# A reordered head: the first expert mixture in banks of its own, weight preparation behind it

**Profile.** How to read it: one execution, slowest core, us unless ns; L and a number is a source line. 1 busy time by engine, 2 the same in 40 slices (tenths; PEclk the granted TensorE clock), 3 DMA queues, 4 the chain that set the end, 5 groups by cost and what they waited for, 6 DMA issues and landing times. The chain is left out here.

```text
span 452.5 us, 11414 instructions; the slowest of 8 cores (447.1 to 452.5 us)
## 1 busy us (share of the span) xinstructions
PE 382.0 (84%) x3691; PEld 286.8 (63%) x3691; DVE 225.0 (50%) x682; ACT 245.2 (54%) x876; POOL 160.5 (35%) x224
## 2 busy tenths in 40 slices
PE   4997569988996999699887739896979999989996
PEld 3973355656865676565565527554658888777675
DVE  2114546665556467455776284555532433454354
ACT  1225347887766788567672222565416754866322
POOL 5214104867544456526863020252203111332020
PEclk9799656999999999689989969995997999999999
DMA  7930003122255264121000000000000000000000
GB/s 171 182 111 1 1 17 76 32 65 49 48 140 141 54 187 106 32 54 41 3 1 1 1 1 1 1 3 1 2 1 3 2 1 3 3 3 1 1 25 23
DMA packets 20536, 18.01 MB, mean 40 GB/s; under 512 B 7552, under 2 KB 15552, under 8 KB 20224
## 3 DMA queue, kind: packets, MB, share of 16 engines
q1 hardware_dynamic: 17600, 13.10, 12.7%
q10 hardware_dynamic: 2880, 4.19, 2.9%
HBM read 7.32 MB, written 2.62 MB: 22 GB/s over the span
## 5 line engine op out<-in xcount | busy, mean ns | idle before, releaser
L1476 POOL TENSOR_TENSOR latent_p<-latent_p,latent_rinv 128x512 f32<-128x512 f32 (+1 forms) x96 | 83.7, 900 | 80.8 <-DVE latent_rinv L1344 80.8
L1419 ACT ACTIVATE latent_p<-bank,latent_nmax 128x128 f32<-128x128 f32 (+3 forms) x128 | 67.4, 540 | 18.6 <-DVE latent_nmax L1339 18.1
L1339 DVE TENSOR_REDUCE latent_nmax<-bank 128x1 f32<-128x384 f32 (+3 forms) x88 | 54.5, 636 | 26.4 <-PE bank L1553 25.9
L1551 PE MATMUL bank<-latent_stack,q_stack 128*128 128x128 f32 (+3 forms) x128 | 53.2, 466 | 16.8 <-ACT latent_p L1419 7.6
L1795 POOL TENSOR_TENSOR local_p<-local_p,local_rinv 128x256 f32<-128x256 f32 x32 | 19.8, 619 | 84.6 <-DVE local_rinv L1843 83.9
L1563 PE MATMUL bank<-ident,latent_p 128*128 128x128 f32 x320 | 45.0, 283 | 4.9 <-POOL latent_p L1476 3.1
L1943 ACT ACTIVATE local_p<-bank,local_nmax 128x65 f32<-128x65 f32 x128 | 38.6, 325 | 11.5 <-DVE local_nmax L1838 11.5
L1427 ACT COPY latent_pT<-bank 128x512 f32<-128x512 f32 x56 | 32.4, 593 | 21.9 <-PE bank L1563 21.5
L1551 PEld LDWEIGHTS bank<-latent_stack,q_stack 128*128 128x128 f32 x128 | 27.4, 216 | 26.5 <-issue 26.2
L1563 PEld LDWEIGHTS bank<-ident,latent_p 128*128 128x128 f32 x320 | 36.5, 147 | 7.8 <-issue 7.5
L371 PE MATMUL bank<-expert_w,moe_xnT 128*128 128x512 f32 x64 | 34.3, 629 | 3.0 <-DVE x_res L236 1.5
(11 more groups left out here) (238 smaller groups left out, 751.2 us busy)
## 6 DMA issues: line engine op xcount, KB each, us to landing
q_stack<-q_high SPq DMA_DIRECT2D x56, 64.0 KB, 2.0
q_stack<-q_low SPq DMA_DIRECT2D x56, 64.0 KB, 2.0
Wqk<-in_L_attn_w_qkv SPq DMA_DIRECT2D x2, 512.0 KB
products_per_g<-fold_buf ACTq DMA_DIRECT2D x1, 1024.0 KB, 5.3
rows_per_h<-products_per_g ACTq DMA_DIRECT2D x1, 1024.0 KB, 6.2
products_per_h<-fold_buf ACTq DMA_DIRECT2D x1, 1024.0 KB, 4.2
x_res<-in_L_attn_x_bld SPq DMA_DIRECT2D x2, 256.0 KB, 4.4
expert_w<-in_L_ffn_expert_w SPq DMA_DIRECT2D x1, 512.0 KB, 6.9
```

Source lines behind the costliest of these rows:

```text
L1339: nc.vector.tensor_reduce(self.nmax[:, u % 2, j0:j1], self.scored(u, beat), AX.X, ALU.max, negate=True).then_inc(self.mx.sem, 1)
L1419: nc.scalar.activation(self.p[:, u % self.PBUFS, j, 0:n], self.scored(u, beat)[:, j - j0, :], ACT.Exp, bias=self.nmax[:, u % 2, j:j + 1], ...
L1476: last = nc.gpsimd.tensor_tensor(pu, pu, bc(self.rinv[:, u % 4, j:j + 2], 2, end - start), ALU.mult)
L1551: nc.tensor.matmul(bank[:, j - j0, :], self.qS[:, (b * NG + g) % 2, j, qb * P:(qb + 1) * P], self.latS[:, b, 0:(qb + 1) * P], start=True, ...
```

**Starting point.**

| what | value |
|---|---|
| measured time, median of 3 (lowest, highest) | 456.64 us (455.65, 458.41) |
| span of the profiled execution, slowest core | 452.5 us (cores: 447.1 to 452.5) |
| PE / PE weight load / DVE / ACT / POOL busy share of the span | 84% / 63% / 50% / 54% / 35% |
| PE busy in 0 to 20 us, in stretches of 5 us | 2.20, 2.61, 3.70, 5.00 us |
| PE busy in 40 to 60 us, in stretches of 5 us | 2.88, 1.08, 4.54, 0.55 us |
| granted TensorE clock in 5 to 25 us, in stretches of 5 us | 1.00, 0.57, 0.75, 1.00 |
| granted TensorE clock in 45 to 65 us, in stretches of 5 us | 0.82, 0.50, 0.84, 0.50 |
| first query projection starts | 50.46 us |
| first scores of the attention start | 59.94 us |

**Computes.**

```python
x = L0_attn_x_bld                                   # (16, 512, 128), two batches of 512 tokens on each core
x = x + 0.5 * _L0_ffn_ref(_layernorm(x), gate_w, gate_b, expert_w, expert_b)     # the head: mixture of 8 experts
x = x + _L0_attn_ref(_layernorm(x), Wq, Wkv_down, Wk_up, Wv_up, Wout)            # latent attention, causal
x = x + 0.5 * _L0_ffn_ref(_layernorm(x), ...)                                    # the mixture again
x = x + 0.5 * _L1_ffn_ref(_layernorm(x), ...)                                    # prototypes
x = x + _L1_attn_ref(_layernorm(x), ...)                                         # local attention
x = x + 0.5 * _L1_ffn_ref(_layernorm(x), ...)

def _L0_ffn_ref(inputs, gate_w, gate_b, expert_w, expert_b):
    gate_logits = jax.nn.softmax(x @ gate_w + gate_b, axis=-1)
    selected = (gate_logits >= THRESHOLD).astype(x.dtype)
    weights = gate_logits * selected
    weights = weights / jnp.where(wsum == 0, jnp.ones_like(wsum), wsum)
    for e in range(E):
        out = out + weights[:, e:e + 1] * (x @ expert_w[e] + expert_b[e])

def _L0_attn_ref(x_bld, Wq, Wkv_down, Wk_up, Wv_up, Wout):      # 16 heads of 64, latent of 32
    q = einsum('bld,dhk->blhk', x, Wq); latent = einsum('bld,dc->blc', x, Wkv_down)
    k = einsum('blc,chk->blhk', latent, Wk_up); v = einsum('blc,chk->blhk', latent, Wv_up)
    attn = softmax(where(causal, einsum('bqhd,bkhd->bhqk', q, k) / sqrt(HD), neg_inf))
    return einsum('bqhd,hdo->bqo', einsum('bhqk,bkhd->bqhd', attn, v), Wout)
```

**Change tried.**

- In the first mixture each half of the experts of a token tile gets a bank out of all eight; VectorE alternates between two token tiles as it adds the low experts.
- The preparation leaves the ticks: six of its ten groups (formerly eleven; keys and values are now transposed as one) are issued behind the mixture's ticks, four behind the transposition of the next norm. The scores wait for what they need, and no longer for all of it ahead of the norm. The filler matmuls of the head are removed, except for the first nine.
- The loads of the latent weights are counted on semaphores of their own and the keys' and values' come first.
- ScalarE runs an exponential of one column at the start of the head, and another at the start of the local stage.
- The statistics of the next norm are taken token tile by token tile.
- Of the first query stack only the first 256 of 512 queries are copied by ScalarE and VectorE, the others by DMA; the scores of unit 2 wait for them.

```diff
 class MoeHead:
-    LOW_AT, HIGH_AT, LOW_OUT, HIGH_OUT, PAIR_AT, ADD_AT = (27, 41, 52, 56), (34, 40, 47, 54), (29, 46, 53, 57), (34, 40, 47, 56), (41, 43, 56, 57), (57, 57, 62, 62)
+
+    LOW_AT, HIGH_AT, TURN_AT, BIAS_AT = (18, 20, 30, 34), (19, 21, 33, 35), 29, 32
+    LOW_OUT, LOW_GAP, BIAS_OUT = (28, 29, 40, 41), 2, 38
+    WT_OUT, HIGH_OUT, PAIR_AT, ADD_AT = 30, (32, 34, 36, 38), (40, 41, 44, 45), (42, 43, 46, 47)
+    MIXED, BIASED = (7, 8, 16, 17), 9
+    LOW_BANK, HIGH_BANK = (0, 2, 4, 1), (1, 3, 5, 3)
...
-    WARM = (1, 1, 5, 2)
-    LOW_AT, HIGH_AT, LOW_OUT, HIGH_OUT, PAIR_AT, ADD_AT = (26, 44, 50, 59), (33, 41, 47, 55), (31, 46, 54, 61), (37, 44, 49, 55), (43, 51, 53, 59), (48, 53, 59, 64)
+    WARM = (0, 1, 5, 2)
+    LOW_AT, HIGH_AT, TURN_AT, BIAS_AT = (26, 44, 50, 59), (33, 41, 47, 55), 29, 36
+    LOW_OUT, LOW_GAP, BIAS_OUT = (31, 46, 54, 61), 1, 38
+    WT_OUT, HIGH_OUT, PAIR_AT, ADD_AT = 31, (37, 44, 49, 55), (43, 51, 53, 59), (48, 53, 59, 64)
+    MIXED, BIASED = (4, 9, 13, 17), 5
...
+    def low_bank(self, use, k):
+        return self.m.banks[MoeHead.LOW_BANK[k]] if use == 0 else self.m.side[0]
+
+    def high_bank(self, use, k):
+        return self.m.banks[MoeHead.HIGH_BANK[k]] if use == 0 else self.m.side[1]
...
+            alternate = int(self.on(use).LOW_GAP == 2 and (e > 0 or k % 2 > 0))
+            if mix.count - alternate > 0:
+                dve.wait_ge(mix.sem, mix.count - alternate)
+            nc.vector.scalar_tensor_tensor(xk, self.low_bank(use, k)[:, e * D:(e + 1) * D], w[:, k, e:e + 1], xk,
                                            ALU.mult, ALU.add).then_inc(mix.sem, 1)
             mix.step()
 
...
-        def experts(k, half, signal):
-            nc.tensor.matmul(m.side[half], self.xnT[:, k * P:(k + 1) * P], m.expert_w[:, half * L:(half + 1) * L],
+        def experts(use, k, half, signal):
+            nc.tensor.matmul(self.high_bank(use, k) if half else self.low_bank(use, k), self.xnT[:, k * P:(k + 1) * P], m.expert_w[:, half * L:(half + 1) * L],
                              start=True, stop=True).then_inc(signal.sem, 1)
...
-            elif t == 29:
+            elif t == self.on(use).TURN_AT:
                 pe.wait_ge(self.w_done.sem, self.w_done.at(use))
                 nc.tensor.transpose(m.side[1][:, 0:P], self.w[:, :, :].rearrange("p k e -> p (k e)"),
                                     m.ident[:, :]).then_inc(self.wt_ps.sem, 1)
-            elif t == 36:
+            elif t == self.on(use).BIAS_AT:
                 pe.wait_ge(self.wt_sb.sem, self.wt_sb.at(use))
-                pe.wait_ge(self.mix.sem, self.mixed(use, 0))
                 if use == 0:
                     pe.wait_ge(m.expert_b_loaded, 16 * NT)
+                else:
+                    pe.wait_ge(self.mix.sem, self.mixed(use, 0))
                 nc.tensor.matmul(m.side[0], self.wT[:, :], m.expert_b[:, :, :].rearrange("p k o -> p (k o)"),
                                  start=True, stop=True).then_inc(self.bias_ps.sem, 1)
             for k in range(NT):
                 if t == self.on(use).LOW_AT[k]:
-                    if k:
-                        pe.wait_ge(self.mix.sem, self.mixed(use, k - 1) + (k == 1))
+                    if use == 0:
+                        if k == 0:
+                            pe.wait_ge(*m.first_loaded)
+                        elif k == 3:
+
+                            pe.wait_ge(self.parts.sem, self.parts.at(0, 1))
+                    elif k:
+                        pe.wait_ge(self.mix.sem, max(self.mixed(use, k - 1), self.biased(use)))
                     else:
                         keep_warm(nc, m, m.side[0], self.WARM[use])
-                        if use == 0:
-                            pe.wait_ge(*m.first_loaded)
-                    experts(k, 0, self.y_low)
+                    experts(use, k, 0, self.y_low)
                 if t == self.on(use).HIGH_AT[k]:
-                    if k:
+                    if use == 0:
+                        if k == 3:
+
+                            pe.wait_ge(self.parts.sem, self.parts.at(0, 2))
+                    elif k:
                         pe.wait_ge(self.parts.sem, self.parts.at(use, k))
                     else:
 
                         pe.wait_ge(self.wt_sb.sem, self.wt_sb.at(use))
-                    experts(k, 1, self.y_high)
+                    experts(use, k, 1, self.y_high)
...
-    PE_AT = (17, 19, 21, 21, 30, 32, 33, 39, 42, 53, 61)
-    WARM_FIRST, WARM = 9, (5, 3, 4, 0, 0, 6, 8, 0, 3, 0, 2)
-    ACT_AT = (18, 27, 28, 28, 31, 36, 36, 49, 57, 58, 65)
+    WARM_FIRST = 9
+    BANK = (7, 0, 2, 5, 6, 1, 7, 6, 2, 1)
+    BEFORE = 6
+    MIXTURE_PE, MIXTURE_ACT = 36, 40
...
-            (self.wq0.rearrange("p c n -> p (c n)"), a["Wq0"].rearrange("d h k -> d (h k)")),
-            (self.wku.rearrange("p c n -> p (c n)"), a["Wk_up"].rearrange("d h k -> d (h k)")),
-            (self.wvu.rearrange("p c n -> p (c n)"), a["Wv_up"].rearrange("d h k -> d (h k)")),
-            (self.wo0, a["Wout0"].rearrange("h k o -> (h k) o").rearrange("(c p) o -> p c o", p=P)),
-            (m.Wdown[:, :].rearrange("d (r c) -> d r c", c=LD), bc(a["Wkv_down"], 1, HG)),
+            (self.wku.rearrange("p c n -> p (c n)"), a["Wk_up"].rearrange("d h k -> d (h k)"), self.kv_loaded),
+            (self.wvu.rearrange("p c n -> p (c n)"), a["Wv_up"].rearrange("d h k -> d (h k)"), self.kv_loaded),
+            (self.wq0.rearrange("p c n -> p (c n)"), a["Wq0"].rearrange("d h k -> d (h k)"), self.q_loaded),
+            (self.wo0, a["Wout0"].rearrange("h k o -> (h k) o").rearrange("(c p) o -> p c o", p=P), self.o_loaded),
+            (m.Wdown[:, :].rearrange("d (r c) -> d r c", c=LD), bc(a["Wkv_down"], 1, HG), self.down_loaded),
...
-        self.all_latent, self.all_proto = (self.latent_loaded, 16 * len(self.latent_loads)), (self.proto_loaded, 16 * len(self.proto_loads))
-        self.transposes = [(self.T0q[:, q:q + 4, :], [self.wq0[:, c, :] for c in range(q, q + 4)], self.all_latent) for q in (0, 4)]
-        self.transposes += [(self.T0k, [self.wku[:, c, :] for c in range(NC)], self.all_latent),
-                            (self.T0v, [self.wvu[:, c, :] for c in range(NC)], self.all_latent)]
-        self.proto_transposes = [(m.protoT[:, :], [self.protos], self.all_proto),
-                                 (m.BT[:, :, :], [self.Bn[:, c, :] for c in range(NR // P)], self.all_proto),
-                                 (m.AT[:, :, :], [self.An[:, c * P:(c + 1) * P] for c in range(NR // P)], self.all_proto)]
+        all_proto = (self.proto_loaded, 16 * len(self.proto_loads))
+        self.transposes = [(self.T0kv, [w[:, c, :] for w in (self.wku, self.wvu) for c in range(NC)], (self.kv_loaded, 32))]
+        self.transposes += [(self.T0q[:, q:q + 4, :], [self.wq0[:, c, :] for c in range(q, q + 4)], (self.q_loaded, 16)) for q in (0, 4)]
...
+        def group(n):
+            act.wait_ge(self.made, n + 1)
+            if n < 3:
+                copy_transposes(n, self.transposes[n])
+            elif n < 5:
+                copy_queries(n, n - 3)
+            elif n < 7:
+                copy_outputs(n, n - 5)
+            else:
+                copy_transposes(n, self.proto_transposes[n - 7])
+        return group
+
+    def scalar(self, act, side):
+        nc, m = self.nc, self.m
+        act.wait_ge(self.ident_ready, 1)
+        nc.scalar.activation(m.table[:, :], m.ident[:, 0:1], ACT.Exp)
+        side.tick(self.MIXTURE_ACT)
+        group = self.scalar_groups(act)
+        for n in range(self.BEFORE):
+            group(n)
...
+    def tensor_groups(self, pe):
+
+        nc, m, moe = self.nc, self.m, self.m.moe
...
+        def group(n):
+            if n == 0:
+                pe.wait_ge(moe.wt_sb.sem, moe.wt_sb.at(0))
+                transpose(n, self.transposes[n])
+            elif n in (1, 2):
+                pe.wait_ge(moe.mix.sem, moe.mixed(0, n - 1))
+                transpose(n, self.transposes[n])
+            elif n == 3:
+                pe.wait_ge(moe.parts.sem, moe.parts.at(0, 3))
+                pe.wait_ge(self.copied, 3)
+                queries(n, 0)
+            elif n == 4:
+                pe.wait_ge(moe.mix.sem, moe.biased(0))
+                queries(n, 1)
+            elif n == 5:
+                pe.wait_ge(moe.mix.sem, moe.mixed(0, 3))
+                pe.wait_ge(self.o_loaded, 16)
+                outputs(n, 0)
+            elif n == 6:
+                outputs(n, 1)
+            else:
+                pe.wait_ge(self.copied, (5, 3, 6)[n - 7])
+                transpose(n, self.proto_transposes[n - 7])
+        return group
+
+    def tensor(self, pe, side):
+        nc, m = self.nc, self.m
         pe.wait_ge(self.ident_ready, 1)
-        keep_warm(nc, m, self.bank(0), self.WARM_FIRST)
-        for t in range(len(m.first_side) + 1):
-            for n in range(self.groups):
-                if self.PE_AT[n] == t:
-                    if n < 4:
```

(114 more changed lines are left out.)

44 lines of the change are left out of this document (17 added, 27 removed).

**After the run.** Run time went down by 4.5%.

The kernel with the change took 435.55 us (median of 4; 434.37 to 436.29) against 456.44 us for the kernel before (median of 4 on the same chip). The ratio is 0.9547, with a 95% interval of 0.9519 to 0.9575: 4.5% faster, some 20.9 us. The profiled execution took 435.42 us; its slowest core (core 0) has a span of 433.8 us.

The account below looks back on a forecast made before the run. The prediction took the head as bound by order and waits, not work. Saving 20 us up to the first scores and giving back 1 us made 456.6 - 20 + 1 = 437.6 us; it said 437.5, within 431 to 446 us.

Parts of the forecast that it names:

- The way to end slower that the prediction named: First stack's DMA half and queued stacks late, or TensorE at lower clock through early attention: over 20 us lost, some 460 us.

**Why the prediction was right, and which of its steps missed.**

The prediction was 437.5 us within 431 to 446 us, and the kernel took 435.55 us instead of 456.44 us. **The main cause is the mixture of experts in the head: from the gate weights to the sums of the next norm it took 24.9 us before and 11.6 us after (medians of the cores), 13.3 of the 20.9 us.** To the mixture's own last addition it is 23.8 and 11.1 us. Little of its work went: the expert products, ScalarE's four times 1.14 us and VectorE's 16 additions are all still there, though the additions take 4.6 us in all instead of 6.8 us, since they alternate between two token tiles. What went above all is waits and what stood between the products. Two groups of changes were measured:

- The preparation of weights, and fillers with it, stood between the mixture's ticks. With all preparation of the old kernel put behind the mixture and its fillers taken out, still in two banks, the mixture took 17.1 us and the kernel 446.7 us against 455.3 us. The two were not moved apart: ahead of the first high experts that ScalarE scaled, the old kernel ran 3.65 us of fillers and some 5 us of preparation.
- All low halves shared one bank and all high halves another. With the new kernel put back into two banks the mixture took 17.0 us, and the kernel was 1.6% (7.2 us) slower than the new one. TensorE and VectorE took turns at the bank, 3.1 us for each token tile. This run also took back the order of the products and VectorE's alternation, so its 5.4 us in the mixture are the price of all three, and the share of the banks alone was not measured. In the new kernel the mixture's end is set by GpSimd (from 21.03 to 27.85 us it waits for no other engine) and no longer by the turns at the bank. The Trainium skill, "PSUM — Partial Sum Buffer", Terms, says that a write by TensorE and a read by ScalarE or VectorE may not meet in the same bank and quadrant. The traces agree as far as they can: in both two-bank kernels TensorE waits until VectorE has read the bank out (0.98 to 1.20 us each time), and no run here lets them meet.

Point by point:

1. *The gate 4.7 us earlier, at 15.5 us, from a table load moved off the path (1.3 us) and a copy that no longer stands before the exponentials (3.5 us).* Right, in both terms: 20.62 to 16.07 us. With the old kernel's preparation moved and its fillers gone, the gate gained 3.43 us; with the early table loads taken out of the new kernel it lost 1.22 us. The Trainium skill, "ScalarE: Activation LUTs", What ACT_TABLE_LOAD costs, gives about 1283 ns for the load, and every trace here has 1.28 us. The same section adds a drain of about 1380 ns to each switch; here the copy behind the load began 0.01 to 0.02 us after the load's end, so none is seen on this path.
2. *The mixture over 17.5 us earlier, at 26.5 us.* Right: its last addition ends 17.29 us earlier, at 27.16 us (medians of the cores). But the prediction laid ScalarE's 6.92 us of idling to preparation alone, and part of what TensorE did then was fillers.
3. *The preparation comes back between mixture and projection, and the first query projection starts near 34 us, 16.5 us earlier.* Right in kind, too good by 1.3 us: 35.68 us, 15.2 us earlier. The two query groups and the output groups ran in part at the lower clock (0.68 and then 0.50 of full in 28 to 38 us). The output groups took 1.92 us each, where the kernel before, at 1.00 there, needed 1.06 us.
4. *The first scores near 40 us, 6 us behind the first projection instead of 9.5 us: 1.8 us from the halved copies and 1.5 us from projections at a higher clock.* This is the step that missed: 43.50 us, 7.8 us behind the projection. Of the 3.1 us by which the saving fell short of 20 us (it was 16.9 us), 1.3 us come from point 3 and 1.8 us from here. The term for the clock was worth next to nothing: the query projection took 2.08 us after and 2.04 us before, both at 0.50 of full clock, and ScalarE's copies began 4.0 us behind the projection's start instead of 4.3 us (slowest cores). The prediction gave no reason for a higher clock. TensorE was busy throughout 30 to 38 us on every core and had the lower level on every core. With 15 fillers put into the preparation the clock was 1.00 there and the projection took 1.10 us. The copies were sized rightly (3.30 us on ScalarE where 3.2 us was put down), but with them halved the last wait is VectorE's chain: its copies 2.39 us, the lowering of the latent stack 1.39 us and the copy of the latents (lat) 0.29 us.
5. *1 us given back behind the first scores by late preparation copies and by 16 DMA issues; the rest only moves.* Missed, to the other side: 16.9 us were saved at the first scores and 20.9 us at the end, so some 4 us were gained there. Up to the local stage the milestones show 3.4 us of it. Of these, 1.20 us lie in units 0 and 1 (the first two blocks of 128 queries), whose 256-wide scores met the upper clock (0.36 instead of 0.56 us) on four of eight cores, before on two. Another 2.15 us lie between unit 2 and the local stage's first copy. There the early table load of the local stage accounts for 1.28 us, a term that the prediction left out although it was in the diff: before, the load stood directly ahead of that copy on all eight cores. Without both early loads the local stage's copy came 2.96 us later and the gate only 1.22 us later. The remaining 0.9 us, and what was gained behind the local stage's start, stay open. No row of TensorE up to 80 us, on any core, puts a wait down to a DMA. The way to end slower that the prediction named leaned on a gap of 10 us from the first scores to unit 2; it was 8.6 us before and 7.4 us after.

So it is partly luck that 437.5 us came so close to 435.55 us: by the end the saving was some 3 us too small at the first scores and some 5 us larger than said behind them, and these two errors have opposite signs. The large terms, points 1 and 2, were sound.

What the halved stack is worth at the end stays open within the measurement: with the whole stack copied by the engines the first scores came 1.48 us later, unit 2 only 0.46 us later, and the ratio to before, 0.9606 (0.9529 to 0.9682), can't be told from 0.9547. What is shown is the way in which the head start shrank: with the whole stack copied by the engines the 256-wide scores of unit 1 took 0.36 us on seven of eight cores (granted clock 0.93 on the slowest core), in the new kernel 0.56 us on four of eight (0.50 on the slowest core).

**What to carry to other kernels.**

When independent work is threaded into a chain in program order, each piece adds its own waits to the chain: look at what ended the idle time of the engine that carries the chain (a copy that waits for a load, ahead of an exponential that is ready), and put such work behind the chain, then count what it costs there (here, with the fillers of that work gone too, 11.2 us won and 6.0 us given back). Where two engines take turns at one buffer, look at what each turn costs (here 1.42 us of waiting a token tile on VectorE), and consider buffers of their own. And don't credit a gain at one point to the end: check the next points, since the clock of TensorE can give it back, and look in the diff for a second place where the same repair was made.

**What the runs showed of the hardware that was not expected.**

- TensorE's granted clock fell to 0.50 in stretches without idle time. In the new kernel (slowest core) TensorE ran 32 instructions of 64x32 from 26.78 us, after 0.87 us of idling, and was busy 2.00 of each 2.00 us from 28 us on; the clock was 0.68 in 28 to 30 us and 0.50 from 30 to 38 us. With 5, 6 and 4 fillers of 128x128 ahead of the first query group, between the two and ahead of the first output group it stayed at 1.00. The idling just before is not enough to explain the fall: in the old kernel with its preparation behind the mixture the same 32 instructions followed with a gap of 0.1 us, and there the clock was 1.00 in 34 to 36 us and 0.50 in 36 to 40 us (slowest core), with TensorE busy 2.00 of each 2.00 us. So here a busy share of 1 did not mean the upper clock. Whether the size of the products or something else decides was not tested.
- The level carries over to work that hasn't changed. Between the milestones of the first score and of unit 2 lie 6.35 us with the whole stack copied by the engines, 7.37 us in the new kernel and 8.58 us with the fillers, and the 256-wide scores ran at 0.56 us on one, four and all eight of the cores. What came earlier before it ran slower, and 1.36 us of head start were 0.15 us at unit 2.
- Dependent additions on VectorE cost more than alternating ones. Four 128x128 additions in a row into the same token tile, each waiting for the one before it, took 1.71 us (0.43 us each); seven that alternate between two tiles took 1.90 us (0.27 us each).
